# Two layers of cross attention and experts: the second expert product with its weights as the stationary side

## What was changed

The second product takes 128 columns of w2 as the stationary side and moves all slots of the expert, so its result is 512 (four banks of 128) x slots. ScalarE adds the bias, now a column, while it empties each bank. TensorE turns the result back, 100 slots at a time, between the second hidden tile's first product and the first tile's second product of the next expert. VectorE multiplies by the gate as it empties the turned rows, and GpSimd scatters them within the next expert. GpSimd's order within an expert becomes: low part of the next quarter's w2, scatter of the expert before, gather for the next expert, the other low parts. The first two experts are written out ahead of the loop, and b2 is loaded once.

```diff
         def experts(eng, program):
-            with eng.Fori(0, E // 2 - 1) as i:
+            for ep in range(2):
+                program(ep, ep, 0, False)
+            with eng.Fori(1, E // 2 - 1) as i:
...
 # GpSimd
+                def scatter(e, par):
+                    nc.gpsimd.tensor_copy(rows_to[:, par], slot_rows[:, bass.ds(e * NS, NS)]).then_inc(rows_to_set, 1)
                     wait_first(pool, rows_to_set, e + 1, passed)
                     for s in range(NS):
                         wait_first(pool, y_ready, e * NS + s + 1, passed)
                         nc.gpsimd.indirect_dma_start(
...
                 def program(e, ep, i, last):
                     for q in range(NQD):
-                        if q == 0 and ahead(ep, last):
-                            gather(e + 1, 1 - ep)
                         if q < NQD - 1 or ahead(ep, last):
                             w2_low(e * NQD + q + 1, (ep * NQD + q + 1) % 2)
-                    wait_first(pool, scattered, e * (16 * NS), passed)
...
+                        if q == 0 and before(i, ep):
+                            wait_first(pool, scattered, (e - 1) * (16 * NS), passed)
+                            scatter(e - 1, 1 - ep)
+                        if q == 0 and ahead(ep, last):
+                            gather(e + 1, 1 - ep)
 # ScalarE
+                def y_bias(e):
+                    act.wait_ge(y_turned, e * NS)
+                    for c in range(DC):
+                        act.wait_ge(y_done, e * DC + c + 1)
+                        nc.scalar.activation(y_cols[:, c], yp[c][:], ACT.Identity,
+                                             bias=b2[:, bass.ds(e * DC + c, 1)]).then_inc(y_biased, 1)
...
                         if q == NQD // 2 and ahead(ep, last):
                             x_high(e + 1, 1 - ep)
+                    y_bias(e)
 # VectorE
+                def y_gate(e, par):
+                    dve.wait_ge(scattered, e * (16 * NS))
+                    for s in range(NS):
+                        dve.wait_ge(y_turned, e * NS + s + 1)
+                        gate = xg[:, par, s, bass.ds(e + D, 1)]
+                        nc.vector.tensor_scalar(y_val[:, s], xp[s % 2][0:NQ].rearrange("p c n -> p (c n)"), gate,
+                                                None, ALU.mult).then_inc(y_ready, 1)
...
+                            if q == 0 and f == 0 and before(i, ep):
+                                y_gate(e - 1, 1 - ep)
...
-                    for s in range(NS):
-                        dve.wait_ge(y_done, e * NS + s + 1)
-                        nc.vector.tensor_tensor(y_val[:, s], yp[s][0:NQ, :], b2_all[:, ep], ALU.add).then_inc(y_biased, 1)
-                    for s in range(NS):
-                        dve.wait_ge(y_biased, e * NS + s + 1)
-                        gate = xg[:, ep, s, bass.ds(e + D, 1)]
-                        nc.vector.tensor_scalar(y_val[:, s], y_val[:, s], gate, None, ALU.mult).then_inc(y_ready, 1)
 # TensorE
+                def turn_back(e):
+                    for s in range(NS):
+                        pe.wait_ge(y_biased, e * DC + DC)
+                        if s >= 2:
+                            pe.wait_ge(y_ready, e * NS + s - 1)
+                        for c in range(DC):
+                            last = nc.tensor.transpose(xp[s % 2][0:NQ, c], y_cols[:, c, s * NQ:(s + 1) * NQ], ident[:])
+                        last.then_inc(y_turned, 1)
...
-                        for s in range(NS):
+                        for c in range(DC):
                             if first:
-                                pe.wait_ge(y_biased, e * NS)
-                            rows = slice(s * NQ, (s + 1) * NQ)
-                            ops = three_passes((h_hi[:, f % 2, rows], h_lo[:, f % 2, rows]), (w2_hi[:, par, f], w2_lo[:, par, f]))
+                                pe.wait_ge(y_biased, e * DC)
+                            cols = slice(c * P, (c + 1) * P)
+                            ops = three_passes((w2_hi[:, par, f, cols], w2_lo[:, par, f, cols]), (h_hi[:, f % 2], h_lo[:, f % 2]))
                             for k, (w, mv) in enumerate(ops):
-                                mm = nc.tensor.matmul(yp[s][0:NQ, :], w, mv, start=(first and k == 0), stop=(final and k == 2))
+                                mm = nc.tensor.matmul(yp[c][:], w, mv, start=(first and k == 0), stop=(final and k == 2))
...
+                            if q == 0 and f == 1 and before(i, ep):
+                                turn_back(e - 1)
```

More of the change, by code:

```diff
@@ L1302, in _, with ffn_stage @@
                     last.then_inc(hot_used, 1)
-def ffn_stage(nc, tag, ident, table, acc, slot_rows, w1, b1_cols, w2, b2, slots, act_func):
+def ffn_stage(nc, tag, ident, table, acc, slot_rows, w1, b1_cols, w2, b2_cols, slots, act_func):
     NS = slots // NQ
@@ L1318, in ffn_stage @@
         b1 = st.sb("b1", [P, E * FT], F32)
-        b2_all = st.sb("b2", [NQ, 2, D], F32)
+        b2 = st.sb("b2", [P, E * DC], F32)
         rows_from = st.sb("rows_from", [NQ, 2, NS], U32)
@@ L1327, in ffn_stage @@
         h_lo = st.sb("h_lo", [P, 2, slots], F32R)
+        y_cols = st.sb("y_cols", [P, DC, slots], F32)
         y_val = st.sb("y_val", [NQ, NS, D], F32)
-        yp = [st.ps(f"yp{s}", [P, D]) for s in range(NS)]
+        yp = [st.ps(f"yp{c}", [P, slots]) for c in range(DC)]
         hp = [st.ps(f"hp{i}", [P, slots]) for i in range(2)]
@@ L1333, in ffn_stage @@
         w_in = [st.sem(f"w_in{i}") for i in range(2)]
-        b_in, b2_in = st.sem("b_in"), [st.sem(f"b2_in{i}") for i in range(2)]
+        b_in = st.sem("b_in")
         w1_hi_d, w1_lo_d, w2_hi_d, w2_lo_d = (st.sem(n) for n in ("w1_hi_d", "w1_lo_d", "w2_hi_d", "w2_lo_d"))
@@ L1339, in ffn_stage @@
         h_done, h_val_d, h_hi_d, h_lo_d = (st.sem(n) for n in ("h_done", "h_val_d", "h_hi_d", "h_lo_d"))
-        y_done, y_biased, y_ready = st.sem("y_done"), st.sem("y_biased"), st.sem("y_ready")
+        y_done, y_biased, y_turned, y_ready = (st.sem(n) for n in ("y_done", "y_biased", "y_turned", "y_ready"))
         scattered, passed = st.sem("scattered"), st.sem("passed")
         def experts(eng, program):
-            with eng.Fori(0, E // 2 - 1) as i:
+            for ep in range(2):
+                program(ep, ep, 0, False)
+            with eng.Fori(1, E // 2 - 1) as i:
                 for ep in range(2):
@@ L1356, in ahead, with before @@
             return not (last and ep == 1)
+        def before(i, ep):
+            return not isinstance(i, int) or i * 2 + ep > 0
         with nc.Block() as block:
@@ L1370, in _ @@
                 sp.dma_start(b1[:], b1_cols).then_inc(b_in, 16)
+                sp.dma_start(b2[:], b2_cols).then_inc(b_in, 16)
                 load(0, 0)
@@ L1380, in program @@
                             load(i, u + 2)
[L1381 to L1384, removed]
                 experts(sp, program)
@@ L1402, in w2_low @@
                     nc.gpsimd.tensor_tensor(w2_lo[:, par], w2_raw[:, par], f32(w2_hi[:, par]), ALU.subtract).then_inc(w2_lo_d, 1)
+                def scatter(e, par):
+                    nc.gpsimd.tensor_copy(rows_to[:, par], slot_rows[:, bass.ds(e * NS, NS)]).then_inc(rows_to_set, 1)
+                    wait_first(pool, rows_to_set, e + 1, passed)
+                    for s in range(NS):
+                        wait_first(pool, y_ready, e * NS + s + 1, passed)
+                        nc.gpsimd.indirect_dma_start(
+                            out=acc, out_offset=bass.IndirectOffsetOnAxis(ap=rows_to[:, par, s:s + 1], axis=0),
+                            in_=y_val[:, s], in_offset=None, compute_op=ALU.add).then_inc(scattered, 16)
                 gather(0, 0)
@@ L1408, in program @@
                     for q in range(NQD):
+                        if q < NQD - 1 or ahead(ep, last):
+                            w2_low(e * NQD + q + 1, (ep * NQD + q + 1) % 2)
+                        if q == 0 and before(i, ep):
+                            wait_first(pool, scattered, (e - 1) * (16 * NS), passed)
+                            scatter(e - 1, 1 - ep)
                         if q == 0 and ahead(ep, last):
                             gather(e + 1, 1 - ep)
-                        if q < NQD - 1 or ahead(ep, last):
-                            w2_low(e * NQD + q + 1, (ep * NQD + q + 1) % 2)
-                    wait_first(pool, scattered, e * (16 * NS), passed)
-                    nc.gpsimd.tensor_copy(rows_to[:, ep], slot_rows[:, bass.ds(e * NS, NS)]).then_inc(rows_to_set, 1)
-                    wait_first(pool, rows_to_set, e + 1, passed)
-                    for s in range(NS):
[L1418 to L1421, removed]
                 experts(pool, program)
+                wait_first(pool, scattered, (E - 1) * (16 * NS), passed)
+                scatter(E - 1, 1)
                 wait_first(pool, scattered, E * (16 * NS), passed)
@@ L1438, in w_high @@
```

(47 more changed lines are left out.)

## The program it belongs to

```python
# layer 0
hid = gelu(einsum('ekh,ehf->ekf', ex, W1) + b1[:, None, :], approximate=False)
out = (einsum('ekf,efh->ekh', hid, W2) + b2[:, None, :]) * G[..., None]
new_x = zeros_like(xt).at[I.reshape(-1)].add(out.reshape(-1, h))
# layer 1
h = relu(einsum('ecd,edf->ecf', expert_in, W1) + b1[:, None, :])
eo = einsum('ecf,efd->ecd', h, W2) + b2[:, None, :]
out = einsum('ecd,nec->nd', eo, combine)
```

## Where the time went without the edit

| | |
|---|---|
| time, median of 3 | 4449.74 us (4439.83 to 4453.96) |
| profiled execution | 4448.47 us, span 4446.3 us |
| busy share of the span | PE 88%, PEld 78%, DVE 59%, ACT 41%, POOL 9% |
| layer 0's expert products | from 2127 us on, for about 650 us |
| layer 1's expert stage | from 4276 us to the end |

### One profiled run, no edit

One profiled execution on the slowest core, in us unless ns is written; L12 is line 12 of the kernel. 1 busy time (PEld: TensorE's weight loads), 2 busy tenths in 40 slices (PEclk: granted clock), 3 DMA queues, 4 the chain that ended last, 5 costly groups with the idle time before them and its releaser, 6 DMA issues. The chain is left out here.

```text
span 4446.3 us, 62969 instructions
## 1 busy us (share of the span) xinstructions
PE 3893.4 (88%) x21562; PEld 3456.9 (78%) x21562; DVE 2611.3 (59%) x4703; ACT 1835.4 (41%) x3256; POOL 419.1 (9%) x221
## 2 busy tenths in 40 slices
PE   5799999988999999583999999479999999997557
PEld 4799999977999999462778787469889888896345
DVE  4466666654565565346454555447777777775544
ACT  2355555544555555210323332135444544453122
POOL 0000000000000000020333342000000000000225
PEclk9899999988999999785999999689999999997768
DMA  3544443414433343322443342242222222220344
GB/s 111 196 132 157 145 131 127 146 45 146 130 103 104 101 122 85 78 77 72 133 128 117 115 124 85 69 163 64 89 69 85 90 63 90 62 64 16 107 140 119
DMA packets 273258, 467.09 MB, mean 105 GB/s; under 512 B 49156, under 2 KB 181380, under 8 KB 260812
## 3 DMA queue, kind: packets, MB, share of 16 engines
q1 hardware_dynamic: 260044, 445.05, 32.1%
q0 software_dynamic: 13056, 19.86, 2.5%
HBM read 291.97 MB, written 101.76 MB: 89 GB/s over the span
## 5 line engine op out<-in xcount | busy, mean ns | idle before, releaser
L723 ACT ACTIVATE a_pt<-a_tp 121x600 fp32r<-121x600 f32 x512 | 344.3, 672 | 748.3 <-PE a_tp L644 748.3
L68 PE MATMUL a_up<-a_wv_hi,a_c_lo 128*121 128x512 f32 x1152 | 475.5, 413 | 77.2 <-DVE a_wv_lo L754 77.2
L68 PE MATMUL a_up<-a_c_hi,a_wk_lo 128*128 128x362 f32 (+1 forms) x1536 | 525.9, 342 | 0.0
L68 PE MATMUL a_up<-a_c_lo,a_wk_hi 128*128 128x362 f32 (+1 forms) x1536 | 506.5, 330 | 0.0
L68 PE MATMUL a_up<-a_c_hi,a_wk_hi 128*128 128x362 f32 (+1 forms) x1536 | 506.1, 329 | 0.0
L717 ACT ACTIVATE a_work<-a_sc,a_neg_max 100x722 f32<-100x722 f32 x497 | 429.5, 864 | 88.9 <-DVE a_neg_max L796 86.7
L796 DVE TENSOR_REDUCE a_neg_max<-a_sc 100x1 f32<-100x722 f32 x497 | 449.3, 904 | 24.7 <-PE a_sc L636 19.1
L644 PE MATMUL a_tp<-ident,a_work 100*121 100x100 f32 x3072 | 418.0, 273 | 43.4 <-DVE a_work L786 33.6
L68 PE MATMUL a_up<-a_wv_lo,a_c_hi 128*121 128x512 f32 x1152 | 455.9, 396 | 0.0
L68 PE MATMUL a_up<-a_wv_hi,a_c_hi 128*121 128x512 f32 x1152 | 455.6, 395 | 0.0
L806 DVE TENSOR_TENSOR a_pt<-a_tp,a_pt 121x600 fp32r<-121x600 f32 x512 | 399.6, 780 | 90.6 <-ACT a_pt L723 75.2
(11 more groups left out here) (257 smaller groups left out, 7482.0 us busy)
## 6 DMA issues: line engine op xcount, KB each, us to landing
f_w_raw<-in_L_w SPq DMA_DIRECT2D x80, 1024.0 KB
a_c_hi<-ctx_parts SPq DMA_DIRECT2D x32, 1452.0 KB, 6.3
a_c_lo<-ctx_parts SPq DMA_DIRECT2D x32, 1452.0 KB, 10.5
a_q_in<-queries SPq DMA_DIRECT2D x512, 50.0 KB, 2.1
a_c_raw<-in_ctx_t SPq DMA_DIRECT2D x16, 1452.0 KB, 6.4
ctx_parts<-a_c_hi SPq DMA_DIRECT2D x16, 1452.0 KB, 4.9
ctx_parts<-a_c_lo SPq DMA_DIRECT2D x16, 1452.0 KB, 8.1
a_kx<-a_k_low SPq DMA_DIRECT2D x256, 90.5 KB, 2.1
```

Of the source, the lines that this page charges most:

```text
L68: last = nc.tensor.matmul(out, w, m, start=(first and n == 0), stop=(final and n == len(todo) - 1))
L723: nc.scalar.activation(pt_hi[:, :, s[2] % HP, :].rearrange("p (a j) q -> p a j q", a=2), tp[0:KR, :, 0:3 * NQ].rearrange("p a (j q) -> p a ...
```

## Measured

About level: a run takes 0.33% more time than it did.

The changed kernel takes 4466.26 us (median of 6 runs, 4463.1 to 4469.61) beside 4452.31 us for the kernel before in the same series (4439.83 to 4457.81): a ratio of 1.0033, with a 95% interval of 1.0019 to 1.0046. It is slower by a third of a per cent.

The account below looks back on a forecast made before the run. The prediction took TensorE as the limit in layer 0's experts and the chain between experts, through GpSimd's gather, in layer 1's. Its sum was 4449.7 - 48 + 62, about 4464 us, range 4425 to 4500.

Parts of the forecast that it names:

- the delay of layer 1's gathers: Layer 1's experts: the gather's issue, behind w2's split and the two scatters, would end about 10 us later.
- the saving on layer 0's matmuls: Layer 0's second product: 1,536 matmuls move 400 columns instead of 512, 49 ns less each, taking away 75 us.
- The term for layer 1: Layer 1's experts: seven later gathers, the first without a scatter, 6 x 10 + 6 less some 4 us, 62 us lost.
- The step of 10 us: Layer 1's experts: the gather's issue ends about 10 us later, counted for six of the seven gathers.
- the discount: Layer 1's experts: only 6 us for the first gather, and some 4 us off for sums and stalls leaving VectorE.
- The term for layer 0: Layer 0's experts: 75 us saved on matmuls, 27 us added for transposes and waits for the gate, 48 us gained.
- The strongest way out: Layer 1's gather still lands before TensorE finishes its expert: only layer 0's gain stays, 4402 us; faster by over 0.3%: chance 0.2.

## Looking back

### Why the prediction was right in its time, and where its sum was not

The forecast was 4464 us; 4466.3 us was measured. The direction was argued rightly, and so were the delay of layer 1's gathers and the saving on layer 0's matmuls. But layer 0's gain was set too high, layer 1's loss too low, and a gain in a third stretch was missing; these three errors (+11, +15 and -25 us) nearly cancel, so that the agreement to 2 us is luck.

**The main cause of the outcome is GpSimd's new order in layer 1, which puts the split of w2 ahead of the next gather.** The forecast said that GpSimd's gather for the next expert would stand behind its split of the next w2 (the making of the low part), which waits for ScalarE, and behind the scatters, and go out about 10 us later for each expert. Layer 1's expert stage grew by 76.6 us, and the steps from one expert's first gather to the next one's grew from 19.4 to 30.0 us on average, 10.6 us each. With the split put behind scatter and gather in the changed kernel, and nothing else altered, the stage fell from 245.9 to 184.2 us and the kernel from 4466.3 to 4418.5 us; with the split put ahead of the gather in the kernel before, and nothing else altered, it rose from 169.3 to 224.5 us. So the place of the split, the one thing moved in both runs, explains 55 to 62 of the 77 us. Of the 15 us by which the stage stays longer with the split last, TensorE's wait for gathers makes up 10 us (39.8 before, 49.6 us) and its busy time 6 us (114.3 and 120.7 us). Turning back alone is 1.04 us an expert there, so the product's new form came out about even, as the forecast had it; why the gathers still come later was not tested.

**The term for layer 1 was 62 us and measured 76.6.** The step of 10 us was right on average; the seven steps grew by 6.6 to 14.1 us. What fell away is the discount: the first step was taken as only 6 us longer and grew by 11.1 us (20.4 to 31.5 us), and 4 us were credited for VectorE's sums that leave, of which the steps show no sign. The forecast also put the whole loss on the wait for the gather. TensorE's wait for it grew by 39.4 us; another 19.2 us are its wait for the hidden values' low part, whose copies on VectorE now fall beside the split, and 17.4 us are longer busy time, at a granted clock of 0.68 instead of 0.80. In one round of the changed kernel that second wait ends at 4304.72 us and the gathered rows come at 4317.05 us, so it lies inside the gather's delay; that a shorter one would not have helped is argued from this and was not tested.

**The term for layer 0 was 48 us and measured 36.8.** The 49 ns saved on each of 1,536 matmuls held (75 us forecast, 78 in the rows), and turning back cost 24 us where 27 were set. The miss is the wait for the hidden values' low part, 14.1 us before and 29.7 after, which the sum left as it was. One such place in the changed kernel's timeline:

```profile
2715.22 4.89 POOL L1405 TENSOR_TENSOR f_w_lo<-f_w_raw,f_w_hi 128x2048 fp32r<-128x2048 f32 x1 [5.59 <-ACT f_w_hi L1446]
...
2715.93 4.40 DVE L1505 CAST f_h_hi<-f_h_val 128x400 fp32r<-128x400 f32 x1 [0.28 <-ACT f_h_val L1465]
...
2720.99 0.45 PE L1560 MATMUL f_yp<-f_h_hi,f_w_lo 128*128 128x400 f32 x1 [1.39 <-DVE f_h_lo L1507]
```

VectorE's copy takes 4.40 us while GpSimd's split runs, and the next one, at 2720.86 us after it, 0.36 us. The copies themselves hardly grew: 29 of layer 0's 128 take over 1 us in either kernel, 105 us together before and 111 us after. With the old product and only the split put ahead of the gather, the wait was 19.4 us, so the order alone gives 5 of the 16 us. A shorter hidden tile on TensorE leaves less time to hide such a copy; that this makes the rest is read from the timeline and was not tested by itself. The Trainium skill, "GPSIMD Engine Reference", section "8. Key points", says that GpSimd shares its SBUF interfaces with VectorE, with contention for those VectorE instructions that run in a 2-port mode or have two SBUF inputs; this trace agrees in the copy's 4.40 beside 0.36 us, while the mode it ran in is not in the profile.

**The missing term is 25 us in a stretch that the change does not touch.** The sum had nothing for layer 1's attention. It runs 24.7 us shorter, as the longer expert program ahead of it moved its loop to another place in TensorE's program. In the kernel before, TensorE stood still twice in each of six turns, 2.4 to 2.9 us together, in five of the six with the clock at 1.2 GHz for some us behind them (0.50 granted from 3174 to 3177 us), while the instruction queue moved 56 packets in 900 us; in the changed kernel it moved 6 in such a stretch. With 64 idle instructions (waits that are already met) put ahead of layer 0's experts, the kernel before fell from 4450.2 to 4424.4 us and lost the stalls; with 96 of them the changed kernel rose from 4466.3 to 4486.8 us and got stalls. No arithmetic differs in either, so the place alone does it. With the new stage in layer 0 alone and layer 1's of before, the stretch stays short (1444.0 us), so the gain comes with the program ahead of the loop. The Trainium skill, "Runtime: NRT & Kernel Launch", section "Instruction fetch mechanics", says that instructions come in blocks of 16 KiB and that a taken branch to a block outside the window that is held stalls until it is fetched; the trace agrees in the packet (1.79 MB in 109 packets is 16.4 KB each) and in stalls that come back in each turn of the loop. Which instruction was missing, and whether a branch led to it, no run shows.

**What the change is worth without that accident.** With the loop free of stalls on both sides it costs 4466.3 - 4424.4 = 42 us, with stalls on both 4486.8 - 4450.2 = 37 us, and the stages say -37 + 77 = 40 us. (The 42 us compares two series, between which the kernel before read 4450 to 4455 us.) With the change in layer 0 alone the kernel took 4391.7 us beside 4455.3 us, and of those 64 us about 25 are the loop's. The strongest way out that the forecast named, a gather that still lands in time, did not come true: TensorE's wait for gathers in layer 1 rose from 39.8 to 79.2 us.

### What to carry to other kernels

Where a serial chain of small steps links one round to the next (scatter, gather, turn, split), read which engine's program order it runs through before putting work for the next round ahead of it: one split of 4.9 us, with its wait for another engine, cost 8 to 9 us a round here, and the same order that lost 55 to 62 us in the short rounds of layer 1 cost 8 us in the long ones of layer 0 with the old product and saved 15 us there with the new one. And compare stages, not only totals: a difference in a stretch whose instructions are the same, with stalls that the profile puts down to nothing and more instruction packets, may be the code's place, and a few idle instructions ahead of the loop show whether it is.

### What the runs showed of the hardware that was not expected

The place of a loop in TensorE's program was worth 20 to 26 us in 4450 us, with stalls of about 1 to 2.3 us, some 55 more packets in the instruction queue and, behind most of them, a clock of 0.50 to 0.62. That is more than the whole measured effect of the change, and it came and went with an edit of TensorE's program ahead of the loop, of 64 idle instructions in one kernel and 96 in the other.
